# The products of a gated long convolution: the slot outside and j inside in VectorE's buffer

## The edit

In `prod`, the word of output j and slot s of a block moves from j * 8 + s to s * 8 + j. The six multiplies keep what they read and in which order; the steps with which they write change. The sum reads the eight slots of a j with a step of eight words (32 bytes), where it read eight words in a row.

```diff
--- before.py
+++ after.py
@@ -778,28 +778,28 @@
                     q, at = qT[s.par(lag)], u * EXT
                     o, w = HD * HD, GH * EXT
 
-                    nc.vector.tensor_tensor(win(prod, 0, [o, LB], [1, 4], [HD, HD]),
+                    nc.vector.tensor_tensor(win(prod, 0, [o, LB], [HD, 4], [1, HD]),
                                             win(y_ps, 0, [YB, LB], [HD, 4], [1, HD]),
                                             win(q, at, [w, LB], [1, 4], [1, HD]), ALU.mult)
 
-                    nc.vector.tensor_tensor(win(prod, 4, [o, LB], [4 * HD, 2], [HD, 4]),
+                    nc.vector.tensor_tensor(win(prod, 4 * HD, [o, LB], [4, 2], [1, 4]),
                                             win(y_ps, 4 * HD, [YB, LB], [0, 2], [1, 4]),
                                             win(q, at + 4, [w, LB], [4, 2], [1, 4]), ALU.mult)
 
 
-                    nc.vector.tensor_tensor(win(prod, 3 * HD + 5, [o, LB], [1, 3], [HD, 5]),
+                    nc.vector.tensor_tensor(win(prod, 5 * HD + 3, [o, LB], [HD, 3], [1, 5]),
                                             win(y_ps, 7 + 3, [YB, LB], [7, 3], [1, 5]),
                                             win(q, at + 2, [w, LB], [-1, 3], [1, 5]), ALU.mult)
 
-                    nc.vector.tensor_tensor(win(prod, 5, [o, LB], [1, 3]),
+                    nc.vector.tensor_tensor(win(prod, 5 * HD, [o, LB], [HD, 3]),
                                             win(y_ps, 7 + 8, [YB, LB], [7, 3]),
                                             win(q, at + 7, [w, LB], [-1, 3]), ALU.mult)
 
-                    nc.vector.tensor_tensor(win(prod, 2 * HD + 5, [o, LB], [-7, 2], [1, 2]),
+                    nc.vector.tensor_tensor(win(prod, 5 * HD + 2, [o, LB], [7, 2], [HD, 2]),
                                             win(y_ps, 7 + 2, [YB, LB], [14, 2], [7, 2]),
                                             win(q, at + 1, [w, LB], [6, 2], [-1, 2]), ALU.mult)
 
-                    nc.vector.tensor_tensor(win(prod, HD + 5, [o, LB], [10, 2]),
+                    nc.vector.tensor_tensor(win(prod, 5 * HD + 1, [o, LB], [2 * HD + 1, 2]),
                                             win(y_ps, 7 + 1, [YB, LB], [23, 2]),
                                             win(q, at, [w, LB], [7, 2]), ALU.mult).then_inc(mul_done, 1)
 
@@ -810,7 +810,7 @@
 
                         turned_in_bank(dve, s, lag + 2, "b1")
                     dst = oT[s.par(lag)][:].rearrange("p l b r -> p (l b) r")[:, :, u * HD:(u + 1) * HD]
-                    nc.vector.tensor_reduce(out=dst, in_=prod[:].rearrange("p (a j s) -> p a j s", j=HD, s=HD),
+                    nc.vector.tensor_reduce(out=dst, in_=win(prod, 0, [HD * HD, LB], [1, HD], [HD, HD]),
                                             axis=AX.X, op=ALU.add).then_inc(red_done, 1)
 
             def residual(s, lag, t):
```

## What the kernel has to compute

```python
# _L0_xattn_ref(k, v, q, ssm_kernel, D, head_dim=8), with k = v = ctx, q = layernorm(x)
kv = jnp.einsum('bhil,bhjl->bijhl', k_, v_)
y = causal_fft_convolution(kv, ssm_kernel)
out = y + kv * D[None, None, None, :, None]
out = jnp.einsum('bijhl,bhil->bjhl', out, q_)      # the sum over i, 8 slots for each j
...
x = x + jnp.tanh(g_xattn[0]) * out
x = x + jnp.tanh(g_ffn[0]) * ffn(layernorm(x))     # gate, up, silu, rms norm, down
```

## Where the time went without the edit

| | |
|---|---|
| time, median of 3 runs | 826.12 us (825.58 to 827.27) |
| profiled execution, own time | 828.41 us |
| its span | 826.6 us |
| TensorE matmul busy | 718.4 us, 87% of the span |
| VectorE busy | 722.0 us, 87% |
| GpSimd busy | 581.8 us, 70% |
| ScalarE busy | 536.7 us, 65% |
| mean granted TensorE clock | 0.966 |

### One profiled run, no edit

One profiled execution on the slowest core, in us unless ns is written; L12 is line 12 of the kernel. 1 busy time (PEld: TensorE's weight loads), 2 busy tenths in 40 slices (PEclk: granted clock), 3 DMA queues, 4 the chain that ended last, 5 costly groups with the idle time before them and its releaser, 6 DMA issues. The chain is left out here.

```text
span 826.6 us, 15045 instructions
## 1 busy us (share of the span) xinstructions
PE 718.4 (87%) x4678; PEld 512.5 (62%) x4678; DVE 722.0 (87%) x1428; ACT 536.7 (65%) x916; POOL 581.8 (70%) x537
## 2 busy tenths in 40 slices
PE   0366668889999999999999999999999999999994
PEld 0256666666767666666666776767666666665442
DVE  0469799999999999999999999999999999999761
ACT  5334415576777776768677676777776768655982
POOL 1697395787878787777777777778687777763450
PEclk9957879999999999999999999999999999999997
DMA  7736614242434434243434242433334233331001
GB/s 267 204 99 216 189 40 116 64 129 50 120 85 108 97 84 118 62 122 73 124 66 124 64 127 58 122 81 108 95 86 112 67 118 74 79 70 49 23 18 37
DMA packets 39774, 81.55 MB, mean 99 GB/s; under 512 B 2128, under 2 KB 2128, under 8 KB 39088
## 3 DMA queue, kind: packets, MB, share of 16 engines
q1 hardware_dynamic: 39728, 80.98, 36.9%
HBM read 72.42 MB, written 8.55 MB: 98 GB/s over the span
## 5 line engine op out<-in xcount | busy, mean ns | idle before, releaser
L469 PE MATMUL y_ps<-kv_hi,toep 128*128 128x288 f32 x1280 | 297.4, 313 | 41.6 <-DVE prod L802 34.8
L469 PEld LDWEIGHTS y_ps<-kv_hi,toep 128*128 128x128 f32 x1280 | 221.2, 196 | 57.6 <-issue 44.2
L1065 POOL TENSOR_TENSOR h<-h,wln 128x512 f32<-128x512 f32 x128 | 164.2, 1285 | 98.7 <-ACT sq_junk L627 98.6
L469 PE MATMUL y_ps<-kv_lo,toep 128*128 128x288 f32 x640 | 194.0, 303 | 0.0
L1089 POOL TENSOR_TENSOR kv_lo<-kv,kv_hi 128x1152 fp32r<-128x1152 f32 x64 | 170.7, 2667 | 8.2 <-ACT kv_hi L645 8.2
L813 DVE TENSOR_REDUCE oT<-prod 128x256 f32<-128x2048 f32 x64 | 145.9, 2280 | 0.1
L781 DVE TENSOR_TENSOR prod<-y_ps,qT 128x1024 f32<-128x1024 f32 x64 | 129.7, 2027 | 15.7 <-PE y_ps L469 13.3
L445 PE MATMUL u_ps<-wu,xT 128*128 128x512 f16 x512 | 132.0, 380 | 5.1 <-DVE h L875 4.8
L445 PE MATMUL g_ps<-wg,xT 128*128 128x512 f16 x512 | 131.8, 380 | 1.3 <-ACT h L637 1.3
L469 PEld LDWEIGHTS y_ps<-kv_lo,toep 128*128 128x128 f32 x640 | 125.6, 196 | 0.7
L430 PE MATMUL d_ps<-wd,hT 128*128 128x512 f16 x512 | 122.5, 383 | 2.2 <-ACT hT L574 2.2
(11 more groups left out here) (119 smaller groups left out, 1048.5 us busy)
## 6 DMA issues: line engine op xcount, KB each, us to landing
toep<-kernel_rows SPq DMA_DIRECT2D x64, 512.0 KB, 5.6
q_rows<-in_x_dram SPq DMA_DIRECT2D x32, 256.0 KB
ctx_rows<-in_ctx_dram SPq DMA_DIRECT2D x32, 256.0 KB
res_rows<-in_x_dram SPq DMA_DIRECT2D x32, 256.0 KB
out_dram<-out_rows SPq DMA_DIRECT2D x32, 256.0 KB
h<-in_L_ffn_w_up_dram SPq DMA_DIRECT2D x3, 1024.0 KB, 17.1
h<-in_L_ffn_w_down_dram SPq DMA_DIRECT2D x3, 1024.0 KB, 7.8
wu<-in_L_ffn_w_gate_dram SPq DMA_DIRECT2D x2, 1024.0 KB, 6.7
```

The source lines that it names most:

```text
L469: last = nc.tensor.matmul(dst, r[:, part, (NB - 1 - d) * P:(NB - d) * P], data[:, c:c + w], start=(d == 0 and m == 0), stop=(d == k and m ...
L1065: nc.gpsimd.tensor_tensor(part, part, wln[:, c * L:(c + 1) * L], ALU.mult).then_inc(b_done, 1)
```

## On the chip

Slower: a run takes 1.2% more time than it did.

The changed kernel takes 837.60 us (836.20 to 837.75) against 826.69 us: a ratio of 1.0122, with a 95% interval of 1.0091 to 1.0152. The profiled execution took 837.75 us and its span is 835.9 us.

The account below looks back on a forecast made before the run. VectorE and TensorE were both taken as nearly full, with VectorE's extra work deciding. Multiplies -1.22 and sum +1.6 us a unit gave 24 us, about half absorbed by idle time: about +11 us, so 837 us, range 797 to 857.

Parts of the forecast that it names:

- The price of a stepped write: Six multiplies: writing eight words apart costs 1.82 ns an element, runs 1.05; writing runs saves 1.22 us a unit.
- The price of a stepped read: The sum's 2048 words, if read at the stepped writes' cost: 3.9 us against 2.28, +1.6 us.
- VectorE's sum: Multiplies and slot sum together on VectorE: net +0.38 us a unit, +1.5 us a stage, 24 us in all.
- the idle time: Idle time should take about half of VectorE's added 24 us, as banks free sooner, leaving about +11 us.
- Work or order: VectorE's order: the longer sum delays the gated products behind it; no separate size given.
- The other side: If the stepped read is free, VectorE loses 1.2 us a unit, TensorE limits: some 798 us; faster 0.29.

## Review

### Why the prediction was right, and which of its terms were not

The main cause of the outcome: the sum reads its 2048 words with a step of 32 bytes and takes 4.10 us where it took 2.28, the cheaper multiplies give back only 1.27 of the 1.82 us, and VectorE's idle time, 2.19 us a stage before, is too little for the four units of a stage. With the sum alone put back to rows the kernel took 782.0 us; with the stepped sum alone, and the old multiplies, 905.6 us, against 827.2 before on the same chip. The stepped read costs 78.5 us by itself, and with it in place the new writes win back 68.0 us: 837.6 us.

**The price of a stepped write (right).** From the six multiplies the prediction read that the write step, and not the step in PSUM, made an element cost 1.82 ns in place of 1.05. The change leaves what the multiplies read as it was and alters only their writes, and the three large multiplies came out at 1.22, 0.42 and 0.65 us (forecast 1.21, 0.41, 0.64). The two small ones rose to 0.33 and 0.34 us (forecast 0.34 and 0.40). In the second of these, two of the four words of a block land side by side (words 50 and 49, one after the other), where the forecast had priced four single words; whether that is the whole difference was not tried. Together -1.27 us, forecast -1.22.

**The price of a stepped read (right in kind, too small).** No row showed one; the prediction gave it the price of a stepped write, 3.9 us. It took 4.10 us, +1.82 where +1.6 was forecast. So the term that was mis-sized is the stepped read. In a kernel whose four sums of a stage read the same number of words with other steps, 8 bytes cost nothing over the row, 12 bytes 0.84 us, 16 bytes 1.60 us and 64 bytes 1.46 us. The Trainium skill, in "Advanced Engine Details and Errata", section "SBUF Cachelines", says that lines are 16 bytes long and that at least two accesses must hit one for full speed. An estimate by that rule from the addresses of these sums: a step of 8 bytes leaves one word in eight alone on its line, 12 bytes nine in sixteen, and 16 bytes or more all of them. The measured prices of nothing, 0.84 and 1.46 to 1.82 us agree with it in their order and roughly in size; why 32 bytes cost more than 16 and 64 it does not say.

**VectorE's sum (too small) and the idle time (too small): two errors that met.** The prediction had +0.38 us a unit and +24 us over the kernel, half of it taken by idle time, so +11 us. The rows gave +0.55 us a unit, 35 us in 64 units, and VectorE's busy time rose by 41.0 us; the other 6 us lie in its other instructions and were not forecast. But its idle time took 31.7 of them, 77% and not half: of 2.19 us a stage 0.35 were left. What remains is 9.3 us of span and 10.9 us of the median. That the time of 837 us came out so near is luck: a term that was too small met a share that was too small. The half was a guess; that the multiplies would release the convolution's banks sooner was right, since the wait of 16.0 us for them between 200 and 700 us is gone.

**Work or order.** The prediction also said that the long sum would delay the gated products behind it, and TensorE does wait 22.7 us for them between 200 and 700 us (3.1 us before). But VectorE idles only 0.35 us a stage in the changed kernel, so with its work as it is another order could win back at most some 6 us in 16 stages (an estimate from that stage). The one exchange that was tried won nothing: with one sum moved behind the gated product that is waited for longest, VectorE's work in a stage stayed at 44.8 us, it idled 1.32 us in place of 0.35, TensorE waited 16.9 us for the next gated product, now behind that sum, and 11.0 us for the last product again, and the kernel took 853.5 us. Other places for the sums were not tried.

**The other side (right in kind, too cautious).** For a free read the prediction had 798 us, with TensorE as the limit. With the sum reading rows TensorE was busy without a gap from 200 to 700 us, but the time was 782.0 us. The prediction let a stage of 44.28 us shrink only by the 1.7 us that TensorE idled, to its busy time of 42.6; the stage fell to 41.8 us, since the busy time of the same 282 matmuls fell by another 0.8 us, at the same granted clock of 1.00.

### What to carry to other kernels

Here a transposition between a producer and a consumer on one engine was paid on one of the two sides. It helps to count the words that each order moves one by one: 1824 of 2048 writes before, against 288 writes and all 2048 reads after, and the order with fewer was the faster one. This is one case, and the two sides did not cost quite the same: a word read with a step of 32 bytes cost about 0.89 ns more than one in a row ((4095 - 2280) / 2048), a word written so about 0.77 ns more (1.82 against 1.05). For the sum a step of two 4-byte words cost nothing (2.29 us against 2.28), and steps of four, eight and sixteen words made it 1.6 to 1.8 times as long (3.74 to 4.10 us); for writes only the step of eight words was measured. When the engine has idle time left, count it first: it swallowed three quarters of the extra work here, and once it was gone, new work and new waiting lengthened the stage (to 46.08 us with 1.32 us of idle time, in the kernel with one sum moved).

### What the runs showed of the hardware that was not expected

The time of a stepped sum is not fixed. The same instruction with a step of 32 bytes took 3.85 to 4.24 us in the changed kernel, and the row read 2.26 to 2.31 us in the kernel before. Two of the sums lie in these windows, the first with TensorE busy throughout and the DMA queues at 2%, the second with TensorE busy for 2.76 of 3.92 us:

```profile
717.05:721.27 4.22, 4.22 (x38) 4.12 (x36) 4.22 (x5) 0.65 (x1) 3.27 (x2) 1.00 0.02 4
693.75:697.67 3.92, 2.76 (x21) 1.56 (x19) 3.92 (x5) 0.77 (x3) 1.27 (x1) 1.00 0.00 0
```

The longer ones fall together with a busy TensorE, and GpSimd is busier in them as well; that one causes the other was not tried. In one pair the DMA queues made no difference: the sum in the same place of another stage took 4.22 us with them at 51%. It is not so for every step: with 16 bytes the sum in that place of the stage took 3.87 us beside a TensorE that was busy throughout, where 32 bytes took 4.22. That sum also read its blocks 60 words apart in place of 64, so the step is not the only difference. Why 32 bytes cost more than both 16 and 64 stays open. It matters for the forecast: at 3.9 us each, the 64 sums would have been 64 x 0.2 = 13 us shorter, most of the 17 us by which VectorE's added work, 41 us, lay above the 24 us forecast.
